# Fewer units with values and rests in one product, a second work bank for the first head, and y's parts one group later

### Which function is being tuned?

```python
q, k, v = (x @ W).reshape(B, T, H, D) for W in (Wq, Wk, Wv)      # B, T, H, D = 2, 2048, 16, 64
q, k = rmsnorm(q, q_rms_w), rmsnorm(k, k_rms_w)
gate = softplus(einsum('bthd,hd->bht', k, u / max(norm(u), 1e-6)) / sqrt(D))
bias = -max(i - j, 0) * (softplus(omega) * slopes)[h] * gate[b, h, j]     # -inf where j > i
attn = softmax(einsum('bihd,bjhd->bhij', q, k) / sqrt(D) + bias)
x = layernorm(x + (attn @ v).reshape(B, T, H * D) @ Wproj)
h = silu((x @ w1.T) * s1) * ((x @ w2.T) * s2)                     # 256 -> 1024
h = gelu((h @ h1.T) * t1); h = gelu((h @ h2.T) * t2)              # 1024 -> 1024, twice
x = layernorm(x + (h @ w3.T) * s3)                                # 1024 -> 256
```

### Which lines change?

Three edits. `merged` takes 12 units a head in place of 15: the even key tiles below the diagonal, no longer the first tile on it; so the last sum of the rests' column is made for key tile 4qb-2. The three units that drop out, one for each of the query blocks 1 to 3, take the path with two products (`V_REST` and `D` columns). Up to the first head's last turn, works (projections, the root's scratch, turns) take `ps_p` and `ps_r` in turn, and each waits for the last work that had its own bank. In the upper half of the feed-forward net the next block's y is projected ahead of the groups 1 to 4 of h1 in place of 0 to 3, and ScalarE splits its parts 2 to 7 ahead of the groups 1 to 3 in place of 0 to 2.

```diff
--- before.py
+++ after.py
@@ -83,7 +83,7 @@
 
 
     qb, kt = UNITS[v]
-    return qb > 0 and kt <= TQ * qb and kt % 2 == 0
+    return kt < TQ * qb and kt % 2 == 0
 
 
 MERGED = [v for v in range(NU) if merged(v)]
@@ -401,6 +401,7 @@
 
         works = [s for s in steps if s[0] in ("project", "turn") or s[0] == "root" and s[2] == 0 or s[0] == "x" and s[1] == 1]
         work_no = {step: i for i, step in enumerate(works)}
+        two_banks = work_no[("turn", 0, NTURN - 1)] + 1
         GATE = 3 + 2 * GATE_PARTS
         ROOT = 3 + 3 * (ROOT_PARTS - 1)
 
@@ -427,13 +428,14 @@
             return (ps_p, ps_v[0], ps_v[1], ps_r)[j % 4]
 
         def work_bank(step):
-            return ps_p
+            return (ps_p, ps_r)[work_no[step] % 2] if work_no[step] < two_banks else ps_p
 
         def work_free(eng, step):
 
-            if work_no[step] < 1:
+            before = [s for s in works[:work_no[step]] if work_bank(s) is work_bank(step)]
+            if not before:
                 return
-            kind, a, b = works[work_no[step] - 1]
+            kind, a, b = before[-1]
             if kind == "x":
                 eng.wait_ge(xt_done, NXT * a + b + 1)
             if kind == "project":
@@ -989,7 +991,7 @@
                         v_last = v_both[n % 2][:, kt, V_REST + D - 1:V_REST + D].bitcast(F32)
                         if kt == 0:
                             nc.vector.tensor_scalar(ps_r[:], e_in, v_last, None, ALU.mult).then_inc(rest_part, 1)
-                        elif kt < TQ * qb:
+                        elif kt < TQ * qb - 2:
                             nc.vector.scalar_tensor_tensor(ps_r[:], e_in, v_last, ps_r[:], ALU.mult, ALU.add).then_inc(rest_part, 1)
                         else:
                             if grp >= 2:
@@ -1403,9 +1405,9 @@
                     if more and o >= OC - 2:
                         split_y(i + 1, o - (OC - 2))
                 for o in range(OC):
-                    if more and o < 3:
-                        split_y(i + 1, 2 * o + 2)
-                        split_y(i + 1, 2 * o + 3)
+                    if more and 1 <= o < OC // 2:
+                        split_y(i + 1, 2 * o)
+                        split_y(i + 1, 2 * o + 1)
                     if o == TURN and more:
                         turn_x(i + 1)
                     act.wait_ge(l2_full, OC * i + o + 1)
@@ -1567,9 +1569,9 @@
                     pe.wait_ge(wt_free, NW)
                 for o in range(OC):
                     col = slice(o * P, (o + 1) * P)
-                    if o < OC // 2 and more:
-                        project_y(i + 1, 2 * o)
-                        project_y(i + 1, 2 * o + 1)
+                    if 1 <= o <= OC // 2 and more:
+                        project_y(i + 1, 2 * o - 2)
+                        project_y(i + 1, 2 * o - 1)
                     if o == TURN and more:
                         turn_x(i + 1)
                     pe.wait_ge(gelu_done, 2 + OC * i + o - 1)
```

### What does the profiler show before the change?

How to read it: one execution, slowest core, us unless ns; L and a number is a source line. 1 busy time by engine, 2 the same in 40 slices (tenths; PEclk the granted TensorE clock), 3 DMA queues, 4 the chain that set the end, 5 groups by cost and what they waited for, 6 DMA issues and landing times. The chain is left out here.

```text
span 3398.1 us, 46981 instructions
## 1 busy us (share of the span) xinstructions
PE 3128.1 (92%) x15088; PEld 2434.4 (72%) x15088; DVE 1898.7 (56%) x4280; ACT 1835.7 (54%) x3185; POOL 1561.4 (46%) x1355
## 2 busy tenths in 40 slices
PE   5699999999899999999999999989999999999998
PEld 4467667667667677676676776677777778788887
DVE  4676676776776776766767667653323332232322
ACT  1376776777776676776667667742222222222222
POOL 4366666666665666666666666713212220000000
PEclk6699999999999999999999999989999999999999
DMA  1322422423423224224224235244323333212120
GB/s 49 89 67 60 105 64 59 109 54 69 103 56 99 65 63 99 67 65 100 67 57 108 55 72 144 77 125 123 107 89 105 110 106 119 73 38 75 40 72 19
DMA packets 210358, 273.98 MB, mean 81 GB/s; under 512 B 68992, under 2 KB 96768, under 8 KB 209984
## 3 DMA queue, kind: packets, MB, share of 16 engines
q1 hardware_dynamic: 210112, 270.97, 30.8%
HBM read 97.25 MB, written 55.90 MB: 45 GB/s over the span
## 5 line engine op out<-in xcount | busy, mean ns | idle before, releaser
L486 POOL TENSOR_TENSOR e_lo<-e_all,e_hi 128x512 fp32r<-128x512 f32 (+1 forms) x832 | 1032.5, 1249 | 655.3 <-ACT e_all L762 581.4
L762 ACT ACTIVATE e_all<-ps_s,bias 128x512 f32<-128x512 f32 (+3 forms) x1280 | 781.6, 622 | 117.6 <-POOL e_lo L486 63.0
L755 ACT ACTIVATE e_hi<-ps_s,bias 128x512 fp32r<-128x512 f32 (+1 forms) x832 | 559.5, 672 | 242.9 <-PE ps_s L1088 146.5
L958 DVE TENSOR_REDUCE maxes<-ps_m 128x1 f32<-128x512 f32 x768 | 519.7, 684 | 218.0 <-PE ps_m L1068 214.9
L1087 PE MATMUL ps_s<-q_twice,k_split 128*128 128x512 f32 (+3 forms) x1280 | 484.2, 378 | 44.9 <-ACT e_all L762 39.2
L1068 PE MATMUL ps_m<-k_ext,q_max 128*128 128x512 f32 (+3 forms) x1280 | 479.2, 390 | 31.8 <-DVE maxes L958 19.6
L1088 PE MATMUL ps_s<-q_ext,k_ext 128*128 128x512 f32 (+3 forms) x1280 | 474.0, 370 | 0.0
L1129 PE MATMUL ps_v<-e_lo,v_both 128*65 128x512 f32 (+1 forms) x832 | 434.5, 522 | 25.1 <-POOL e_lo L486 25.1
L1068 PEld LDWEIGHTS ps_m<-k_ext,q_max 128*128 128x128 f32 x1280 | 246.0, 193 | 210.1 <-DVE maxes L958 96.4
L955 DVE CUSTOM_DVE_ANT_0 ps_m<-ps_m,mask_row 128x128 f32<-128x128 f32 (+3 forms) x512 | 252.9, 495 | 224.7 <-PE ps_m L1068 224.0
L1087 PEld LDWEIGHTS ps_s<-q_twice,k_split 128*128 128x128 f32 x1280 | 245.9, 192 | 115.8 <-ACT e_all L762 55.2
(11 more groups left out here) (219 smaller groups left out, 6674.5 us busy)
## 6 DMA issues: line engine op xcount, KB each, us to landing
q_twice<-q_max SPq DMA_DIRECT2D x256, 128.0 KB, 2.4
yt<-y_out SPq DMA_DIRECT2D x128, 130.0 KB
k_ext<-kq_hi SPq DMA_DIRECT2D x128, 128.0 KB, 2.3
q_max<-kq_hi SPq DMA_DIRECT2D x128, 128.0 KB, 2.4
k_split<-kq_hi SPq DMA_DIRECT2D x128, 128.0 KB, 2.5
k_split<-kq_lo SPq DMA_DIRECT2D x128, 128.0 KB, 2.4
q_ext<-kq_lo SPq DMA_DIRECT2D x128, 128.0 KB, 2.4
hidden<-gelu SPq DMA_DIRECT2D x64, 256.0 KB, 2.0
```

Source lines behind the costliest of these rows:

```text
L486: on.tensor_tensor(e_lo[:, i % LO_RING, off:QB], e_all[:, u_ % E_RING, off:QB], e_hi[:, i % HI_RING, off:QB].bitcast(F32), ALU.subtract).t ...
L755: nc.scalar.activation(e_hi[:, i % HI_RING, off:QB], ps_s[u_ % 2][:, off:QB], ACT.Exp, bias=by).then_inc(hi_done, 1)
L762: nc.scalar.activation(e_all[:, u_ % E_RING, off:QB], ps_s[u_ % 2][:, off:QB], ACT.Exp, bias=by).then_inc(ex_done, 1)
L958: nc.vector.tensor_reduce(maxes[:, qt, kc:kc + 1], ps_m[m % 2][:, 0:width], AX.X, ALU.max).then_inc(mx_free, 1)
```

### How fast was the old version?

| | before |
|---|---|
| time, median of 3 (lowest, highest) | 3391.06 us (3385.82, 3391.17) |
| the profiled execution: its time, its span | 3400.01 us, 3398.1 us |
| busy: TensorE, its weight load | 3128.1 us (92%), 2434.4 us |
| busy: VectorE, ScalarE, GpSimd | 1898.7, 1835.7, 1561.4 us |
| mean granted clock of TensorE | 0.962 |
| granted clock, 30 to 78.3 us (projections of the first pair) | 0.50 |
| TensorE busy, 30 to 78.3 us | 36.76 us |
| TensorE busy, 200 to 1300 us (attention) | 1021.01 us of 1100 |
| TensorE busy, 2300 to 2700 us (upper half) | 379.44 us of 400 |

### What was expected?

TensorE, busy 92% of the span, was taken to bound nearly all of the kernel. Attention 8, start 21 and feed-forward 46 us summed to 75 us saved, so 3316 us was expected, between 3292 and 3345.

### Did it help?

Run time went down by 2.2%.

| | before | after |
|---|---|---|
| time, median (lowest, highest) | 3391.11 us (3385.82, 3392.60), 4 runs | 3315.0 us (3311.89, 3316.57), 4 runs |
| ratio after / before (95% interval) | | 0.9777 (0.9760 to 0.9794) |
| profiled span | 3398.1 us | 3314.2 us |
| TensorE busy | 3128.1 us | 3100.9 us |
| VectorE busy | 1898.7 us | 1835.4 us |

What follows compares the result with a forecast made beforehand.

Steps and rivals of the forecast that it cites:

- Feed-forward: Upper half of the feed-forward net: putting 24 products ahead removes seven 5.0 us waits and the slow 3.5 us after each, 46 us.
- normalising has one group less to hide behind: Feed-forward net: the shorter room left for normalising, two groups, should suffice; no cost was counted.
- Start: First projections and turns: two banks, the turns and half of a possible clock gain together give minus 21 us.
- a second bank hides ScalarE's copy: First projections: two banks hide ScalarE's copy and its handshakes, 15 x 0.93 = 14 us.
- the clock might rise: First projections: if the unbroken run lifts the clock from 1.2 GHz, another 10 us go; half was counted.
- The turns: Start of the kernel: with two work banks the turns gain some 2 us.
- Attention: Attention: minus 30 us of waits, plus 22 us of added products, net minus 8 us.
- The first: Attention: with the last sum made earlier, TensorE's 43.3 us wait in 15 stalls should go; minus 30 us was counted.
- a third comes back elsewhere: Attention: VectorE is still crowded where the stalls lie, so a third of the 43.3 us returns as other waits.
- The second step: Attention: 96 units get two products instead of one merged product, adding 96 x 0.23 = 22 us to TensorE's work.
- The third step: Attention: VectorE loses 96 instructions, 72 us at 0.75 us apiece, off an engine mostly slack; no gain of its own was counted.

### Why the sum came out right though some of its terms did not

The change took 76 us off 3391 us, and the prediction said 75 us. By part: in the feed-forward net 46 us were predicted and the edit alone measured 41 us (33 to 48); at the start 21 us against 29 us (24 to 35) for the edit alone; in attention 8 us against 8 us (4 to 13), but by terms that were wrong and offset each other. The three edits alone give 78 us in sum. That the whole came within 1 us of the forecast is luck: the start gave 8 us more than its term and the feed-forward net 5 us less.

The main cause of the 76 us is the feed-forward edit: TensorE no longer stands for y_lo (39.6 us of waits before, 5.2 us after) and no longer runs slowly behind each of these waits. Next come the gaps between the first projections and the low clock that went with them (29 us), and last VectorE's load in attention (8 us).

**Feed-forward, right.** The step was: TensorE stands for 5.0 us in each of seven blocks until y's first part is split, then runs 3.5 us at a granted clock of 0.53, and a group of 24 products put ahead hides the first and so spares the second. With this edit alone the wait for y_lo went from 39.6 to 4.8 us; of what is left, 4.3 us is the first block's, which the edit does not touch. After the change the same stretch of a block is busy without a gap at a granted clock of 1.00. That normalising has one group less to hide behind cost nothing: after the change the last block's normalised x was ready at about 2752.2 us, and its turn began at 2757.8 us.

**Start, right in kind, the clock undersized.** The step was: a second bank hides ScalarE's copy behind the next projection (14 us), the turns gain 2 us, and the clock might rise, worth 10 us, counted half. The first scores came 26.4 us earlier, and the projections account for it alone: their last product began at 77.2 us before and at 51.2 us after. With 0.6 us of idle at each projection TensorE had stayed at 1.2 GHz (granted clock 0.50) for 46 us; without the gaps it went to 2.4 GHz at about 37.1 us, after 5.3 us of unbroken products. Worked out from the timeline: sixteen projections at the slow spacing of 1.93 us would take 31 us, 15 us less than the 46 us of before; they took 20 us, so the clock gave the other 11 us, and the prediction had counted 5 us for it. The distance of two products at 1.2 GHz was 0.32 us, at 2.4 GHz 0.18 us. The page "TensorE: Matmul & The Clock Gate" of the Trainium skill has the distance of two products at 1.2 GHz as the columns over the clock (section "Wait — 56ns, not 53.3ns?"); by that it would be 322 ns for 386 columns, an estimate. The trace agrees, with 0.32 us. For 2.4 GHz the same section has the columns over the clock and about 2.5 ns more, by which 386 columns would take 163 ns, an estimate too; here 0.18 us were measured, and the measurement decides.

The turns gave nothing, where 2 us were forecast. Timeline of the kernel before:

```profile
96.42 1.09 PE L1055 MATMUL ps_p<-ident,raw 128*128 128x128 f32 x4 [18.74 <-DVE bias_out L929]
...
102.36 0.45 PE L1068 MATMUL ps_m<-k_ext,q_max 128*128 128x128 f32 x1 [2.17 <-DMA k_ext<-bias_rows]
```

and of the kernel after:

```profile
69.19 1.09 PE L1057 MATMUL ps_r<-ident,raw 128*128 128x128 f32 x4 [17.61 <-DVE raw L912]
...
75.95 0.44 PE L1070 MATMUL ps_m<-k_ext,q_max 128*128 128x128 f32 x1 [4.72 <-DMA k_ext<-bias_rows]
```

The first turn, in its own bank, no longer waits for the end of the gate's chain and comes 27.2 us earlier, 1 us more than the projections. But the first maxes wait for the rows that this same chain sends by DMA, and come 26.4 us earlier: the microsecond is handed back.

**Attention, right by offsetting errors.** Three steps were given. The first: TensorE's stalls before the product that reads last_rest (VectorE's last sum for a block of queries), 43.3 us, go when that sum is made earlier, and a third comes back elsewhere. All of it came back. With 15 merged units a head as before the change, but none on the diagonal, so that only the place of the merged products and of their sums changed, the stalls were gone and the kernel took 1.0007 of before (0.9996 to 1.0018); TensorE was idle for 141.6 us of attention in place of 135.4 us. One pair of heads shows why. Before:

```profile
612.59 0.75 DVE L997 SCALAR_TENSOR_TENSOR last_rest<-e_hi,v_both,ps_r 128x512 fp32r<-128x512 f32 x1
...
613.49 0.41 PE L1107 MATMUL ps_v<-last_rest,to_last 128*64 128x512 f32 x1 [2.89 <-DVE last_rest L997]
613.51 0.31 DVE L929 STREAM_TRANSPOSE bias_out<-bias_in 128x128 f32<-128x128 f32 x1
...
614.82 0.60 PE L1055 MATMUL ps_p<-ident,raw 128*128 128x128 f32 x4
```

After:

```profile
582.26 0.75 DVE L999 SCALAR_TENSOR_TENSOR last_rest<-e_hi,v_both,ps_r 128x512 fp32r<-128x512 f32 x1
...
583.38 0.39 PE L1109 MATMUL ps_v<-last_rest,to_last 128*64 128x512 f32 x1
...
585.78 0.31 DVE L931 STREAM_TRANSPOSE bias_out<-bias_in 128x128 f32<-128x128 f32 x1
...
586.20 0.63 PE L1057 MATMUL ps_p<-ident,raw 128*128 128x128 f32 x4 [1.35 <-DVE bias_out L931]
```

Last_rest and bias_out (the last step of the gate's chain for the next pair of heads) stand close behind each other in VectorE's queue, their starts 0.9 us apart before the change (612.59 and 613.51 us). TensorE needs both within a few products, since the next pair's turn wants the bank in which the root's scratch lies until bias_out is made. Waiting for the first had hidden the wait for the second.

The second step: 96 more products of 0.23 us lengthen the path by 22 us. Their price did not reach the end. Two kernels with the same VectorE work, 12 and 15 merged units, took 1.0003 and 1.0007 of before, and the one with 96 more products had TensorE idle for 18.7 us less. In a stretch where TensorE stands for 135 us waiting for other engines, added products can fill waits; the error was to charge all of them to the path because the engine is busy for 92% of the span. How the price splits is not shown: the kernel with 96 more products also lost more to the low clock, some 33 us against 21 us (estimated from the granted clock), and its VectorE instructions stand at another place.

The third step: VectorE's 72 us (63 us less busy time were measured) come off an engine that is mostly slack, and so are worth nothing by themselves. It is slack on average, but not in the stretch of each pair where the root, the gate and the norms crowd it, and there TensorE waits for it. The gain of the edit hangs on this load: 12 merged units a head, with nothing else changed, took 0.9976 of before, and with 96 instructions of VectorE put back whose result nobody reads 1.0003, about 9 us more. The kernel with 12 units and the last sum left on the diagonal took 0.9955, with stalls of 33.3 us in place of 43.3 us at last_rest. So the gain needs VectorE's relief, and it does not need the last sum to be made earlier.

By which way the relief reaches TensorE is not shown. With the instructions put back the stalls for bias_out were 30.1 us in place of 20.2 us, but TensorE's idle time in all was nearly the same, 122.9 and 121.8 us. The 12.0 us by which this stretch of the trace was longer lie in its busy time (1950.2 against 1939.3 us), and some 8 us of them in the low clock (33 against 25 us, an estimate: in windows of 4 us, the busy time by the share of the clock that was lacking).

What stays open too is why the kernel with the last sum left on the diagonal was, by 7 us, faster than the edit's own choice. TensorE's idle time was nearly the same in both (123.4 and 121.8 us); the low clock cost some 16 us in the one trace and 25 us in the other, by the same estimate. So where VectorE's instructions lie may count as well as how many there are, and what sets the low clock from one kernel to the next was not found.

### What carries over to other kernels?

When two waits hang on neighbouring places of one engine's queue, removing the first can merely uncover the second, as here, where 43.3 us at one came back at others in full. Added work on the busiest engine need not cost its full time where that engine stands waiting: 96 products, put at 22 us, made no difference that could be measured. Work taken off a half-idle engine can pay where others wait for it, 9 us here. A gap that is removed can also give back the slow clock that went with it, and that part can be nearly as large as the gaps: 11 us beside 15 us at this start. And when two kernels differ by a few us, compare busy time and granted clock as well as the waits: here one wait grew by 10 us while the idle time in all stayed the same.

### What did the runs show of the hardware?

Short regular gaps went with the lower clock: 46 us of projections with 0.58 us idle in every 2.89 us ran at a granted clock of 0.50 from end to end, while the same products without the gaps ran at 0.99 from 37.1 us on, 5.3 us after the first of them. With the second work bank alone it was the same, 0.96 from 37.1 to 51.6 us. The recorded clock alone would not settle it: in four of the other traces it says 1.00 for projections with the gaps, though their products start 0.32 us apart as they do where it says 0.50, against 0.18 us where they run without gaps. In attention single stalls of 2.9 us were sometimes followed by low clock and sometimes not: after one that ended at 1142.7 us the clock was 0.57 from 1144 to 1148 us, after one that ended at 613.5 us the next twelve microseconds had 1.00.

```profile
1144.00:1148.00 4.00, 4.00 (x15) 2.94 (x13) 2.20 (x3) 2.98 (x6) 3.04 (x3) 0.57 0.47 117
```
